# Five unrolled batch loops of an eight-batch cross-attention kernel become loops that run on the engines

## The chip, the cores and the metric

The kernel runs on one core of one Trainium2 chip. The metric is the device time of one execution in microseconds (us), and the median of several executions is compared.

## The reference

Eight batches of 256 tokens with 1024 features go through one block of cross-attention with 32 heads of 32 features. Keys and values are both the context itself, split into heads; only the query has a weight matrix.

```python
mu = jnp.mean(hidden_states, axis=-1, keepdims=True)
var = jnp.var(hidden_states, axis=-1, keepdims=True)
x = (hidden_states - mu) * jax.lax.rsqrt(var + LN_EPS) * ln_gamma + ln_beta
Q = _split_heads(x @ Wq.T)
K = _split_heads(memory_keys)
V = _split_heads(memory_values)
scores = jnp.einsum('bhsd,bhtd->bhst', Q, K) * scale
scores = jnp.where(mask, scores, -jnp.inf)
probs = jax.nn.softmax(scores, axis=-1)
attn = jnp.einsum('bhst,bhtd->bhsd', probs, V)
out = attn.reshape(B, S, HIDDEN) @ Wout.T
return residual + out
```

## The kernel before

Each of the five engines has its own instruction stream, written by hand: SyncE (SP) issues all DMAs, GpSimd (POOL) scales and shifts the normalised input, TensorE (PE) multiplies and transposes, ScalarE (ACT) takes exponentials and splits values into a high and a low fp16 part, VectorE (DVE) takes row maxima, low parts and the layernorm. They meet only in semaphores that count upward over the whole kernel. A wait for batch b is therefore a threshold that depends on b, as in `sum_done >= b * STEPS + n - 1` (line 406).

A setup stage transposes and splits both weight matrices (`wq_transposes`, `wo_transposes`) and prepares batch 0. Then each engine runs `iteration(b, ...)` eight times. One iteration has two halves. The S half has 16 steps (`STEPS`, n = 0 to 15): `scores_s` makes scores with query rows on the partitions, DVE takes their negated maxima (`max_step`, line 706), ACT exponentiates and sums them (`row_sums`, line 560). Between the steps PE transposes the next batch's input and context (`z_transposes`, `k_transposes`) and does the output product of the batch before (`o_matmuls`, line 394). From maxima and sums DVE makes the logarithm of each row's sum (`lse_half`, `lse_rows`, lines 711 to 737). The T half has 8 groups g: `scores_t` makes the scores transposed (line 436), ACT exponentiates them (line 577), `probs_times_v` multiplies by the values (line 448), and the rest of the time PE does the next batch's query product (`q_matmuls`, line 369).

SP refills stacked copies of keys and queries (`fill_k_stack`, `fill_q_stack`: twelve DMAs each per half of the heads, lines 152 and 171). `q_stack` for h = 0 of the next batch has to be there when its first step begins (the wait at lines 403 and 404).

Nothing is scheduled by a compiler: the order is that of the Python code. Where a loop over batches stands in Python, the program holds one copy of the body for each batch, and every threshold and address is a constant. `known(b, n)` leaves out waits that only the first batch would make void.

Of the kernel before, what the change touches and what calls it, by code (L numbers as in the profile page):

```python
# [15 lines left out]
B, S, D = 8, 256, 1024  # L16
# [29 lines left out]
def xattn(nc, x, ctx_in, mask, wq, wout, gamma, beta, out):  # L46
    es = ExitStack()
    with es:
# [85 lines left out]
        def _(sp):  # L134
# [55 lines left out]
            def iteration(b, pb, first, last, more):  # L190

                if not first and not last:
                    sp.wait_ge(pv_ready, b * G)
                    load_c(b + 1, 1 - pb)
                if not first:
                    sp.wait_ge(q_lo, b * FILLS + 4)
                    fill_q_stack(1)
                    store_out(b - 1, 0)
                    load_res(b - 1, 2)
                    store_out(b - 1, 1)  # L200
                    load_res(b - 1, 3)
                if not last:
                    fill_k_stack(b + 1, 1 - pb, 0)
                if more:
                    sp.wait_ge(zt_ready, (b + 2) * FILLS)
                    load_x(b + 2)
                if not first:
                    store_out(b - 1, 2)
                fill_l_rows(b, 0)
                fill_l_rows(b, 1)  # L210

                if not first:
                    store_out(b - 1, 3)
                if not last:
                    fill_k_stack(b + 1, 1 - pb, 1)
                load_res(b, 0)
                if not last:
                    sp.wait_ge(q_lo, (b + 1) * FILLS + 2)
                load_res(b, 1)
                if not last:  # L220
                    sp.wait_ge(t_ready, b * STEPS + STEPS // 2)
                    fill_q_stack(0)
# [36 lines left out]
                sp.wait_ge(q_lo, 2 * h + 2)  # L259
                fill_q_stack(h)  # L260
            iteration(0, 0, True, False, True)
            for b in range(1, 5, 2):
                iteration(b, 1, False, False, True)
                iteration(b + 1, 0, False, False, True)
            iteration(5, 1, False, False, True)
# [11 lines left out]
        @block.gpsimd  # L277
        def _(pool):
            pool.memset(ident[:], 0.0).then_inc(ident0, 1)
            pool.wait_ge(ident0, 1)  # L280
            pool.affine_select(out=ident[:], in_=ident[:], compare_op=ALU.not_equal, fill=1.0, base=0,
                               pattern=[[-1, P]], channel_multiplier=1).then_inc(ident_ok, 1)

            def scale_and_shift(a):
                for st in range(ST):
                    pool.wait_ge(norm_done, a * ST + st + 1)
                    pool.tensor_tensor(x_nat[:, st], x_nat[:, st], gamma_b[:], ALU.mult).then_inc(gamma_done, 1)  # L287
                    pool.wait_ge(gamma_done, a * ST + st + 1)
                    pool.tensor_tensor(x_nat[:, st], x_nat[:, st], beta_b[:], ALU.add).then_inc(z_done, 1)  # L289

            pool.wait_ge(gb_in, 2 * DMA)
            scale_and_shift(0)
            for a in range(1, B):
                scale_and_shift(a)

        @block.tensor
        def _(pe):
# [213 lines left out]
                wo_transposes(2 * m + 1)  # L511
            pe.wait_ge(row_in, (1 + L_ROWS) * DMA)
            iteration(0, 0, True, False)
            for b in range(1, B - 1, 2):
                iteration(b, 1, False, False)
                iteration(b + 1, 0, False, False)
            iteration(B - 1, 1, False, True)
# [3 lines left out]
        def _(act):  # L521
# [63 lines left out]
            def iteration(b, first, last):  # L585
                for n in range(STEPS):
                    if not last:
                        if n in Z_STEPS:
                            z_split(b + 1, Z_STEPS.index(n))
                        if n in K_STEPS:  # L590
                            k_split(b + 1, K_STEPS.index(n))
                    if first and n == Q_STEP_FIRST:
                        q_split(b + 1, 0)
                    row_sums(b, n)
                    if n == STEPS // 2:
                        ln_sums(b, 0)
                    if n == STEPS // 2 + 1:
                        exp_ln(b, 0)
                ln_sums(b, 1)
                exp_ln(b, 1)  # L600
                splits = Q_SPLITS_FIRST if first else Q_SPLITS
                for g in range(G):
                    if not last and g in splits:
                        q_split(b + 1, splits.index(g))
                    exp_step(b, 2 * g, first)
                    exp_step(b, 2 * g + 1, first)
                    if g >= 2:
                        att_split(b, g - 2, first)
                att_split(b, G - 2, first)
                if not last:  # L610
                    q_split(b + 1, 3)
                att_split(b, G - 1, first)
# [12 lines left out]
                wo_split(2 * m)  # L625
                wo_split(2 * m + 1)
            iteration(0, True, False)
            for b in range(1, B - 1):
                iteration(b, False, False)
            iteration(B - 1, False, True)  # L630

# [1 line left out]
        def _(dve):  # L633
# [193 lines left out]
                        normalise(1, st)  # L827
            iteration(0, True, False, True)
            iteration(1, False, False, True)
            for b in range(2, B - 2):  # L830
                iteration(b, False, False, True)
            iteration(B - 2, False, False, False)
            iteration(B - 1, False, True, False)
# [24 lines left out]
```

## Time and profile before

| | |
|---|---|
| median of 3 executions | 630.89 us (626.77, 630.89, 630.9) |
| the profiled execution | 630.9 us, of which 629.1 us is the span of the trace |
| mean granted TensorE clock | 0.986 of full speed |
| busy: PE, ACT, DVE, POOL | 93%, 73%, 60%, 13% of the span |
| instructions recorded | 12,713 |

Times in a trace count from the start of its span. PE means matrix products, PEld the loads of their weights, which overlap them; SPq is the DMA issuing of SyncE. Waits, register instructions and branches are not shown as busy time.

### The profile page before, as it was taken

What the parts mean: (1) busy time and instruction counts of PE and PEld (TensorE: products, weight loads), DVE (VectorE), ACT (ScalarE), POOL (GpSimd) and SP (SyncE); (2) the same over time, 40 slices, a digit from 0 to 9 for tenths busy, and PEclk for the clock granted to TensorE, in tenths of its full rate; (3) what the DMA queues carried; (4) which work ended last, traced back from release to release, by engine and by line L of the source; (5) the groups of instructions that cost most, each with busy time, mean ns of one, the idle gap of its engine ahead of it and who ended that gap; (6) DMA issues with size and microseconds to landing.
All of it is one profiled execution on the core that took longest, in us unless ns stands there. A gap on an engine that the chain in (4) does not pass through costs nothing.

```text
span 629.1 us, 12713 instructions
## 1 busy us (share of the span) xinstructions
PE 583.6 (93%) x4768; PEld 394.2 (63%) x4768; DVE 380.1 (60%) x813; ACT 457.0 (73%) x1377; POOL 80.7 (13%) x38
## 2 busy tenths in 40 slices
PE   3698597999999999999999999999999999998897
PEld 3587365665776558765776567665776567644443
DVE  6857677468663795368654785378654782278211
ACT  2633889789856986689767986689767985699740
POOL 2405000410023000600032000600041000000000
PEclk9899789999999999999999999999999999999899
DMA  8769212452424332443334252343244232321202
GB/s 339 263 214 196 68 34 87 109 146 85 120 73 121 113 104 102 118 118 98 107 111 123 72 162 57 107 118 108 96 117 128 66 100 56 98 52 67 71 2 101
DMA packets 37023, 69.65 MB, mean 111 GB/s; under 512 B 8833, under 2 KB 10081, under 8 KB 36962
## 3 DMA queue, kind: packets, MB, share of 16 engines
q1 hardware_dynamic: 36962, 68.84, 36.9%
q8 instruction: 38, 0.62, 0.5%
q14 instruction: 23, 0.19, 0.1%
HBM read 34.61 MB, written 8.39 MB: 68 GB/s over the span
## 4 chain that ended last, share of the span: by engine, by line
PE 66%; DVE 12%; ACT 11%; SPq 4%; issue 3%; DMA 3%; DVEq 0%
PE mm L369 20%; PE mm L394 17%; PE pv L448 10%; PE score L436 9%; ACT score L560 9%; PE score L412 6%; DVE nmax L706 5%; SPq L152 2%; PE pv L334 2%; DMA x_nat<-in_x 2%; DVE o_buf L748 1%; PE pv L349 1%; ACT probs L577 1%; SPq L171 1%; PE score L305 1%
## 5 line engine op out<-in xcount | busy, mean ns | idle before, releaser
L560 ACT ACTIVATE score<-score,nmax 128x256 f32<-128x256 f32 x512 | 231.7, 475 | 16.3 <-DVE nmax L706 15.5
L706 DVE TENSOR_REDUCE nmax<-score 128x2 f32<-128x512 f32 x256 | 163.9, 684 | 46.2 <-PE score L412 45.7
L369 PE MATMUL mm<-zT,wqT 128*128 128x256 f16 x1536 | 185.1, 274 | 2.0 <-DVE zT L657 2.0
L394 PE MATMUL mm<-woT,aT 128*128 128x512 f16 x768 | 183.6, 379 | 1.5 <-DVE o_buf L748 1.5
L577 ACT ACTIVATE probs<-score 128x1024 f32<-128x1024 f32 x128 | 123.9, 1022 | 73.3 <-PE score L436 73.0
L369 PEld LDWEIGHTS mm<-zT,wqT 128*128 128x128 f16 x1536 | 150.1, 98 | 23.6 <-issue 2.9
L394 PEld LDWEIGHTS mm<-woT,aT 128*128 128x128 f16 x768 | 74.7, 98 | 73.1 <-DVE o_buf L748 4.4
L560 ACT ACTIVATION_READ_ACCUMULATOR score<-score,nmax 128x1 f32 x512 | 120.5, 235 | 0.0
L741 DVE TENSOR_TENSOR aT<-pv,aT 128x256 f16<-128x256 f32 x64 | 26.9, 423 | 114.6 <-ACT aT L583 113.8
L412 PE MATMUL score<-k_stack,q_stack 97*128 97x256 f16 x512 | 78.8, 277 | 17.0 <-ACT score L560 13.9
L287 POOL TENSOR_TENSOR x_nat<-x_nat,gamma_b 128x1024 f32<-128x1024 f32 x16 | 42.7, 2666 | 391.8 <-DVE x_nat L697 391.8
L412 PEld LDWEIGHTS score<-k_stack,q_stack 97*128 97x128 f16 x512 | 47.3, 98 | 53.6 <-ACT score L560 26.7
L436 PE MATMUL score<-q_stack,k_stack 100*128 100x256 f16 x512 | 68.4, 275 | 2.9 <-ACT probs L577 1.1
L448 PE MATMUL pv<-probs,ctx_sb 128*32 128x256 f32 x1024 | 69.4, 389 | 0.9 <-DVE aT L741 0.6
L436 PEld LDWEIGHTS score<-q_stack,k_stack 100*128 100x128 f16 x512 | 45.5, 98 | 30.4 <-issue 18.1
L448 PEld LDWEIGHTS pv<-probs,ctx_sb 128*32 128x32 f32 x1024 | 27.5, 110 | 26.0 <-ACT probs L577 8.0
L289 POOL TENSOR_TENSOR x_nat<-x_nat,beta_b 128x1024 f32<-128x1024 f32 x16 | 37.7, 2355 | 1.3
L748 DVE SCALAR_TENSOR_TENSOR o_buf<-mm,res 128x512 f32<-128x512 f32 x32 | 21.8, 680 | 17.3 <-PE mm L394 17.3
L583 ACT ACTIVATE aT<-pv 128x256 f16<-128x256 f32 x64 | 24.8, 391 | 9.0 <-PE pv L448 9.0
L662 DVE SCALAR_TENSOR_TENSOR qT<-mm,qT 128x512 f16<-128x512 f32 x32 | 22.1, 690 | 14.2 <-ACT qT L552 13.7
L552 ACT ACTIVATE qT<-mm 128x512 f16<-128x512 f32 x32 | 19.5, 610 | 14.4 <-PE mm L369 14.4
L546 ACT ACTIVATE zT<-pv 128x512 f16<-128x512 f32 x32 | 19.2, 602 | 8.1 <-PE pv L334 8.1
(46 smaller groups left out, 327.2 us busy)
## 6 DMA issues: line engine op xcount, KB each, us to landing
k_stack<-kT SPq DMA_DIRECT2D x192, 64.0 KB, 2.0
q_stack<-qT SPq DMA_DIRECT2D x192, 64.0 KB, 2.1
x_nat<-in_x SPq DMA_DIRECT2D x8, 1024.0 KB, 5.5
ctx_sb<-in_ctx SPq DMA_DIRECT2D x8, 1024.0 KB, 6.5
res<-in_x SPq DMA_DIRECT2D x32, 256.0 KB, 3.1
out<-o_buf SPq DMA_DIRECT2D x32, 256.0 KB, 2.1
probs<-in_L_xattn_Wq SPq DMA_DIRECT2D x8, 512.0 KB, 7.0
probs<-in_L_xattn_Wout SPq DMA_DIRECT2D x8, 512.0 KB, 5.8
```

The lines of the kernel that those rows point to most:

```text
L287: pool.tensor_tensor(x_nat[:, st], x_nat[:, st], gamma_b[:], ALU.mult).then_inc(gamma_done, 1)
L289: pool.tensor_tensor(x_nat[:, st], x_nat[:, st], beta_b[:], ALU.add).then_inc(z_done, 1)
L369: last = pe.matmul(mm[i % 2][:, m2 * S:(m2 + 1) * S], wqT[:, wp, k, m * P:(m + 1) * P], zT[:, zp, k, :], start=(v2 == 0), stop=(v2 == KT * ...
L394: last = pe.matmul(mm[i % 2][:], aT[:, ap, k, st * P:(st + 1) * P], woT[:, wp, k, nh * 512:(nh + 1) * 512], start=(v == 0), stop=(v == O_M ...
L412: last = pe.matmul(score[n % 2][:, j, :], q_stack[0:S_ROWS, h, j, gl, st * P:(st + 1) * P], k_stack[0:S_ROWS, pb, h, j, gl, :], start=True ...
L436: last = pe.matmul(score[n % 2][:, j, :], k_stack[0:T_ROWS, pb, h, j, gl, tt * P:(tt + 1) * P], q_stack[0:T_ROWS, h, j, gl, :], start=True ...
L448: last = pe.matmul(pv[g % 2][DH * j:DH * (j + 1), 0, :], ctx_sb[:, pb, tt, g * P + DH * j:g * P + DH * (j + 1)], probs[:, g % 2, tt, j, :] ...
L560: last = act.activation(score[n % 2][:, j, :], score[n % 2][:, j, :], ACT.Exp, bias=nmax[:, st, h, j, gl:gl + 1], accum_out=sums[:, st, h, ...
L577: act.activation(probs[:, g % 2, tt], score[n % 2][:], ACT.Exp).then_inc(exp_done, 1)
L706: dve.tensor_reduce(nmax[:, st, h, at, gl], score[n % 2][:, at, :], AX.X, ALU.max, negate=True).then_inc(max_done, 1)
L741: dve.tensor_tensor(aT[:, 1, g, :], pv[g % 2][:, 0, :], aT[:, 0, g, :], ALU.subtract).then_inc(a_lo, 1)
L748: dve.scalar_tensor_tensor(out=o_buf[:, i % 2, :], in0=mm[i % 2][:], scalar=1.0 / W_SCALE, in1=res[:, i % 2, :], op0=ALU.mult, op1=ALU.add ...
```

## The change

In each of the five streams the Python `for` around the middle batches becomes a `Fori`, a loop in the program itself whose index is kept in a register.

```diff
@@ SyncE
-            for b in range(1, 5, 2):
+            with sp.Fori(1, 5, 2) as b:
                 iteration(b, 1, False, False, True)
                 iteration(b + 1, 0, False, False, True)
@@ GpSimd
-            for a in range(1, B):
+            with pool.Fori(1, B) as a:
                 scale_and_shift(a)
@@ TensorE
-            for b in range(1, B - 1, 2):
+            with pe.Fori(1, B - 1, 2) as b:
                 iteration(b, 1, False, False)
                 iteration(b + 1, 0, False, False)
@@ ScalarE
-            for b in range(1, B - 1):
+            with act.Fori(1, B - 1) as b:
                 iteration(b, False, False)
@@ VectorE
-            for b in range(2, B - 2):
+            with dve.Fori(2, B - 2) as b:
                 iteration(b, False, False, True)
```

The bodies are passed through this often: SP 2 times (two batches each), POOL 7, PE 3 (two batches each), ACT 6, DVE 4. So the jump back to the top of a body is taken once on SP, six times on POOL, twice on PE, five times on ACT and three times on DVE. The batches outside the loops stay as they were. Data instructions keep their number and order. Inside a body each threshold that depends on b is computed by register instructions (REGISTER_ALU, and ISA for several register operations in one), and so are the addresses of DMAs that touch x, the context, the output and the mask row of a batch. One body of PE holds 1032 matrix instructions, 69 REGISTER_ALU, 22 ISA and 10 pure waits; one of ACT 104 ACTIVATE, 61 REGISTER_ALU and 6 ISA; one of DVE 97 data instructions, 54 REGISTER_ALU and 15 ISA; one of SP 132 DMAs, 11 REGISTER_ALU and 28 ISA.

On PE, where batch 2 ends and batch 3 begins. Before, in a row:

```order
L448 MATMUL pv<-probs,ctx_sb 32x256 [waits a_lo,exp_done]
L448 MATMUL pv<-probs,ctx_sb 32x256 x7
L412 MATMUL score<-k_stack,q_stack 128x256 [waits exp_done,q_in0,k_in0]
L412 MATMUL score<-k_stack,q_stack 128x256 x3
L334 MATMUL pv<-ident,x_nat 128x128 [waits a_lo,z_done]
L334 MATMUL pv<-ident,x_nat 128x128 x3
```

Now, the last rows of the body:

```order
L445 REGISTER_ALU [waits exp_done]
L448 MATMUL pv<-probs,ctx_sb 32x256 [waits a_lo]
L448 MATMUL pv<-probs,ctx_sb 32x256 x7
L514 REGISTER_ALU
L514 COMPARE_AND_BRANCH
```

and, at the top of the body, to which it jumps:

```order
L514 ISA
L404 ISA [waits k_in0]
L408 ISA [waits q_in0]
L412 MATMUL score<-k_stack,q_stack 128x256 [waits exp_done]
L412 MATMUL score<-k_stack,q_stack 128x256 x3
L323 ISA
L331 ISA [waits z_done]
L334 MATMUL pv<-ident,x_nat 128x128 [waits a_lo]
```

A register instruction, a branch, and three ISA instructions now lie between the last product of one batch and the first scores of the next.

On ACT, in the S half. Before:

```order
L546 ACTIVATE zT<-pv 128x512 [waits zt_ready]
L560 ACTIVATE score,sums<-score,nmax 128x256 [waits max_done]
L560 ACTIVATE score,sums<-score,nmax 128x256
L560 ACTIVATE score,sums<-score,nmax 128x256 [waits max_done]
L560 ACTIVATE score,sums<-score,nmax 128x256
```

Now:

```order
L543 REGISTER_ALU
L546 ACTIVATE zT<-pv 128x512 [waits zt_ready]
L559 REGISTER_ALU
L560 ACTIVATE score,sums<-score,nmax 128x256 [waits max_done]
L560 ACTIVATE score,sums<-score,nmax 128x256
L559 REGISTER_ALU
L560 ACTIVATE score,sums<-score,nmax 128x256 [waits max_done]
L560 ACTIVATE score,sums<-score,nmax 128x256
```

Two or three register instructions stand in each step, each ahead of the instruction that waits.

On SP, in the T half, between the last `l_rows` DMAs and the refill of `q_stack`. Before:

```order
L177 DMA q_stack<-l_rows 1x16x256 x2
L188 DMA out<-o_buf 128x512 [waits o_done]
L152 DMA k_stack<-kT 32x1024 [waits k_in1,k_lo]
L152 DMA k_stack<-kT 32x1024 x11
L156 DMA k_stack<-k_stack 1x16x256
L183 DMA res<-in_x 128x512
L183 DMA res<-in_x 128x512 [waits q_lo]
L171 DMA q_stack<-qT 32x1024 [waits t_ready]
```

Now:

```order
L186 REGISTER_ALU
L188 DMA out<-o_buf 128x512 [waits o_done]
L160 REGISTER_ALU
L152 DMA k_stack<-kT 32x1024 [waits k_in1,k_lo]
L152 DMA k_stack<-kT 32x1024 x11
L156 DMA k_stack<-k_stack 1x16x256
L183 ISA
L183 DMA res<-in_x 128x512
L183 ISA [waits q_lo]
L183 DMA res<-in_x 128x512
L221 ISA
L171 DMA q_stack<-qT 32x1024 [waits t_ready]
```

Five register instructions are added there, and the out, mask and two res DMAs take their addresses from registers.

## Rows read from the trace of the kernel before

**Rows 1.** The page: busy us (share of the span) xinstructions of each engine.

```profile
PE 583.6 (93%) x4768; PEld 394.2 (63%) x4768; DVE 380.1 (60%) x813; ACT 457.0 (73%) x1377; POOL 80.7 (13%) x38
```

**Rows 2.** Stretches of one iteration: us, PE, PEld, DVE, ACT, POOL busy, PEclk, DMA.

```profile
131.40:201.30 69.90, 68.86 (x582) 46.99 (x581) 44.32 (x97) 54.91 (x169) 9.89 (x4) 1.00 0.37 107
...
411.00:480.90 69.90, 68.86 (x582) 47.01 (x581) 44.34 (x97) 54.93 (x169) 9.89 (x4) 1.00 0.37 108
```

**Rows 3.** PE in order of time, two places of an S half: start, us, what.

```profile
216.91 0.39 PE L394 MATMUL mm<-woT,aT 128*128 128x512 f16 x1 [0.25 <-DVE o_buf L748]
...
234.81 0.61 PE L412 MATMUL score<-k_stack,q_stack 97*128 97x256 f16 x4 [0.79 <-ACT score L560]
```

**Rows 4.** PE in order of time where batch 1 ends and batch 2 begins.

```profile
198.67 1.26 PE L369 MATMUL mm<-zT,wqT 128*128 128x256 f16 x10
199.86 1.07 PE L448 MATMUL pv<-probs,ctx_sb 128*32 128x256 f32 x16
200.87 0.61 PE L412 MATMUL score<-k_stack,q_stack 97*128 97x256 f16 x4
```

**Rows 5.** ACT in order of time at the same place and in two S steps.

```profile
196.24 1.94 ACT L577 ACTIVATE probs<-score 128x1024 f32<-128x1024 f32 x2 [1.51 <-PE score L436]
...
201.00 0.38 ACT L583 ACTIVATE aT<-pv 128x256 f16<-128x256 f32 x1 [0.43 <-PE pv L448]
201.95 0.60 ACT L546 ACTIVATE zT<-pv 128x512 f16<-128x512 f32 x1 [0.57 <-PE pv L334]
...
204.34 0.60 ACT L546 ACTIVATE zT<-pv 128x512 f16<-128x512 f32 x1
204.83 0.45 ACT L560 ACTIVATE score<-score,nmax 128x256 f32<-128x256 f32 x1
...
205.28 0.45 ACT L560 ACTIVATE score<-score,nmax 128x256 f32<-128x256 f32 x1
...
206.73 0.60 ACT L546 ACTIVATE zT<-pv 128x512 f16<-128x512 f32 x1
```

**Rows 6.** The page's DMA queues that load instructions: packets, MB, share of 16 engines.

```profile
q8 instruction: 38, 0.62, 0.5%
q14 instruction: 23, 0.19, 0.1%
```

**Rows 7.** The page's DMA issues: count, KB each, median us to landing.

```profile
q_stack<-qT SPq DMA_DIRECT2D x192, 64.0 KB, 2.1
...
q_stack<-l_rows SPq DMA_DIRECT2D x48, 8.0 KB, 2.0
```

**Rows 8.** DVE in order of time near the end of an S half.

```profile
226.75 0.18 DVE L713 TENSOR_TENSOR lse_t<-nmax,ln_s 128x32 f32<-128x32 f32 x1
...
230.71 0.41 DVE L731 SCALAR_TENSOR_TENSOR l_rest<-l_rows,pv 16x256 f32<-16x256 f16 x1
231.15 0.28 DVE L733 CAST l_rows<-l_rest 16x256 f16<-16x256 f32 x1
```

**Rows 9.** SP's DMA issues in order of time, from the last `l_rows` of a batch.

```profile
175.39 1.77 SPq L177 DMA_DIRECT2D q_stack<-l_rows  x3
177.20 0.58 SPq L188 DMA_DIRECT2D out<-o_buf  x1
177.88 8.49 SPq L152 DMA_DIRECT2D k_stack<-kT  x12
186.41 0.59 SPq L156 DMA_DIRECT2D k_stack<-k_stack  x1
187.05 1.06 SPq L183 DMA_DIRECT2D res<-in_x  x2
188.15 8.42 SPq L171 DMA_DIRECT2D q_stack<-qT  x12
201.00 0.38 SPq L139 DMA_DIRECT2D ctx_sb<-in_ctx  x1
```

## The prediction, made before the changed kernel ran

> **What bounds the kernel now.** First I read the busy shares: PE is busy for 93% of the span, ACT for 73%, DVE for 60% [rows 1]. A share is an average, so the second view is a table of stretches, each one iteration long. Every middle iteration takes 69.90 us, and in each PE is busy for 68.86 us at its full clock of 2.4 GHz [rows 2]. The third view is PE's own timeline with its waits. In a whole iteration it waits twice for another engine, 0.25 us for DVE's residual add and 0.79 us for ACT's sums at the end of the S half [rows 3]; everywhere else its groups follow each other without a hole, also from one batch to the next (product at 199.86, scores of the next batch at 200.87) [rows 4]. So in the middle batches, the ones that change, PE is the bound, with some 1 us of slack in 69.9. Whatever delays PE's next instruction there is paid in full; whatever delays another engine is free up to that engine's slack.
>
> **What the change can act on.** No data instruction goes or comes, so what moves is control: (a) jumps back, (b) register instructions, (c) DMAs with computed addresses, (d) less program to load. The profiled execution took 630.9 us, 1.8 us more than its span and the same as the median of three, so I add to 630.9. A difference under about 1%, 6.3 us here, is one that a measurement of this kernel can hardly tell from none.
>
> **(a) The jumps.** Two queues carry instructions: q8 moved 38 packets in 0.62 MB, q14 moved 23 in 0.19 MB [rows 6]. PE has 4768 products and as many weight loads [rows 1] and 175 pure waits, 9711 instructions, and 0.62 MB over them is 64 bytes each: q8 is PE's, 16.3 KB or some 256 instructions a packet. The program is not resident; it arrives in pieces while it runs. A body of PE is two batches, 2 x 582 products and loads [rows 2] and a hundred control instructions, about 2430 instructions or 155 KB, more than nine packets. I take it that its top has to be fetched again when the branch at its end is taken, twice.
>
> What a fetch costs: no row shows one that something waits for. The nearest are small DMAs, 2.0 us from issue to landing [rows 7], and a packet's own time: 0.5% of 16 engines' 629.1 us over 38 packets is 1.3 us [rows 6]. The floor is 2.0 us; the sum, 3.3 us, is what I take, since those DMAs are in small packets and this is one of 16 KB; the ceiling is 4.6 us, if a packet of PE's own that was already under way has to end first.
>
> What hides it: the stream reaches the jump before PE has worked off what is queued. The last thing that holds the stream up is the wait for the exponentials, which end at 196.24 + 1.94 = 198.18 [rows 5]. Behind it stand 16 pairs of load and product. PE executes them in 1.01 us [rows 4], and I assume that they are issued no slower, so by 199.2. The queued work lasts until 200.87 [rows 4]. The cover is 1.7 us.
>
> What else stands in the row: one register instruction and the branch ahead of the fetch, three ISA ahead of the first scores. No row times one. From below the nearest is the gap between two issues of SP, 187.05 to 188.15 less 1.06, 0.04 us [rows 9]; from above the shortest whole DMA issue, 0.38 us [rows 9]. I take 0.1 us, nearer to the gap, as neither moves data. The next scores start at 199.2 + 0.2 + 3.3 + 0.3 = 203.0 instead of 200.9: 2.1 us late, twice, **+4.3 us**. With the floors it is 199.2 + 2.0 + 0.2 = 201.4, 0.5 us each and +1.1; with the ceilings 199.2 + 4.6 + 1.9 = 205.7, 4.8 us each and +9.6. The jump into the body at its first entry goes to the next address, which would be on its way in any case; if it also starts a fetch, it adds one more such term, 2.1 us.
>
> The Trainium skill (Runtime: NRT & Kernel Launch, "Instruction fetch mechanics") says that TensorE's instruction memory holds 128 KiB and the others' 32 KiB, in which code is loaded ahead in order, and that a taken branch to a target outside of it stalls for a fetch. The 16.3 KB packets agree with its block of 16 KiB; no row here shows the stall. The Trainium skill (Advanced Engine Details and Errata, "Control Flow Timing") gives 51 and 108 ns for branches; with that alone and no fetch, (a) would be nothing, since 1.7 us cover it.
>
> The other engines jump too, ACT five times. ACT's stream is last held up when the last scores come, before 196.24, and has six instructions to queue; its next work is the split at 201.95 [rows 5]. Its packets are half as large, so 2.0 us and a fraction: hidden behind 5 us. DVE is no later. SP jumps once, after its refill ends at 188.15 + 8.42 = 196.57, and issues nothing before 201.00 [rows 9]: hidden. POOL is idle for most of an iteration. If their streams did not run ahead, ACT's five jumps would cost about 2.4 us each; that goes into a rival.
>
> **(b) Register instructions.** PE gains 91 in two batches, of which about twenty stand where a pure wait stood. At 0.1 us that is 4 us of sequencing an iteration, beside 582 pairs that need little: free as long as the stream is ahead. DVE gains 69 an iteration. The row that counts is its chain at the end of the S half, since PE's 0.79 us wait hangs on it. There dependent instructions start 0.03 us after the one they wait for (230.71 + 0.41, then 231.15) [rows 8]: the waiting one must have been ready, its predecessors decoded. So a register instruction ahead of it is decoded in time, and I take **0**. For ACT the same; its step of z_transposes is the tightest, 2.39 us from 204.34 to 206.73, of which 0.49 + 4 x 0.45 = 2.29 is work [rows 5]. If register instructions were served between the work, 2 or 3 of them at 0.1 would use up that 0.1 us and more.
>
> **(c) SP.** From 175.39 to 196.57 SP issues without a pause, and the last DMA lands 2.1 us later, at 198.7 [rows 7, 9]. PE wants `q_stack` at 200.87 [rows 4]: slack 2.2 us. Five register instructions are 0.5 us; four DMAs take addresses from registers, from 0 to one further whole issue each (0.38 to 0.58 us [rows 9]), since the nearest row of such work is an issue itself. I take 0.1 each. 0.9 us is below the slack: **0**. At the ceiling, 5 x 0.38 + 2.0 = 3.9, it would be 1.7 us late in each of SP's four looped batches.
>
> **(d) Less to load** is worth nothing: in the middle iterations PE waits for no DMA, and PE's body is fetched on each pass anyway.
>
> Sum: 630.9 + 4.3 = **635.2 us**; from 632.0 to 640.5 by (a)'s ends, 642.6 with the first entry.
>
> **The rivals.** *The jump is free* (0.20). The top of the body is kept, or the stream is further ahead than 1.7 us. For it: branches alone are cheap by every row. Against it: 155 KB in a program that is loaded in pieces. Time 630.9, with at most half a us for ISA.
>
> *SP becomes late* (0.12), slower. The mechanism is (c): DMAs with computed addresses hold SP up, `q_stack` comes after PE wants it. It decides from 2.2 us of added issue between 175.39 and 200.87. With 1.7 us a batch over four batches it is +6.8 beside (a): 642.0; with 0.7 a batch, 638.0.
>
> *Streams do not run ahead of register waits* (0.10), slower: a wait against a register holds the stream, and each register instruction falls between the work. DVE has 14 of them from `lse_t` at 226.75 to the maxima behind `l_rows`, +1.4 us an iteration in four of them, 5.6; ACT is late by 0.1 to 0.2 in 16 steps of six iterations, about 14 if PE cannot absorb it; ACT's jumps 5 x 2.4 = 12, partly the same time. I put it at 650. Rows 8 speak against it for constant waits; of register waits no row tells.
>
> *Faster by over 1%* (0.03): code packets that get out of the way of data. I find no wait in the middle that it could shorten.
>
> **How the numbers follow.** The forecast has 0.55. Its upper quarter lies above 637.2, so slower by over 1% is 0.14 from it, 0.09 from the SP case and 0.10 from the streams: 0.33. Faster is 0.03, the same 0.64. The range must take in the free jump from below and the SP case and the first entry from above; leaving out the streams and the faster case, 0.13, it goes from 629.5 to 645.0.
>
> **What would show it.** In the changed profile: a hole on PE of about 2 us with no releaser, or "issue", before L412 where the body starts again, at about 271 and 413, and none at 131 (the entry), 201 or 343 (middle of the body); all other boundaries as now. The packets of q8 stay near 38, those of q14 fall or stay if small bodies are kept. ACT steps of 2.39 us and DVE gaps of 0.03 us stay. SP's refill of `q_stack` ends no more than 1 us later. I am wrong if PE waits for `q_stack` DMAs at the start of batches, if gaps appear between DVE's `l_rows` instructions, or if there is no hole at the jumps.

## The result: 3.3% slower, and the profile after

| | before | changed |
|---|---|---|
| median, us (lowest to highest, runs) | 630.1 (626.77 to 630.9, 4) | 650.74 (645.79 to 653.34, 4) |
| profiled execution, us (span) | 630.9 (629.1) | 647.76 (646.0) |

The ratio is 1.033, with a 95% interval from 1.025 to 1.041. The time lies 15.5 us above the forecast of 635.2 and 5.7 us above the upper end of the range, 645.0. The medians differ by 20.6 us, the two profiled spans by 16.9 us.

The page first: busy time and instruction counts of PE, the two queues that carry instructions (packets, MB, share of 16 engines), and the shares of the chain that ended last.

```profile
PE 586.4 (91%) x4768; PEld 394.7 (61%) x4768; DVE 378.4 (59%) x813; ACT 457.5 (71%) x1377; POOL 80.8 (13%) x38
...
q8 instruction: 44, 0.72, 0.5%
q14 instruction: 14, 0.11, 0.1%
...
PE 65%; DVE 10%; ACT 10%; issue 6%; DMA 4%; SPq 4%; DVEq 0%
```

As many products as in [rows 1], and PE is busy for only 2.8 us longer. q8, which is PE's, brings six packets more than in [rows 6] although the program is shorter, and q14 brings nine less. "issue", time in which an engine waited for nothing that the profile shows, has 6% of the chain. In the kernel before it had 3%:

```profile
PE 66%; DVE 12%; ACT 11%; SPq 4%; issue 3%; DMA 3%; DVEq 0%
```

The table of stretches finds where the time went. Its columns are those of [rows 2].

```profile
130.00:200.00 70.00, 68.97 (x583) 47.05 (x581) 44.41 (x98) 55.06 (x169) 9.89 (x4) 1.00 0.38 107
...
270.00:345.00 75.00, 68.11 (x535) 46.32 (x536) 42.47 (x93) 52.36 (x163) 9.89 (x4) 0.93 0.35 99
345.00:415.00 70.00, 68.97 (x584) 47.12 (x582) 44.45 (x97) 55.05 (x170) 9.89 (x4) 1.00 0.39 108
415.00:490.00 75.00, 66.87 (x530) 44.59 (x528) 43.90 (x96) 51.90 (x165) 7.18 (x3) 0.93 0.33 94
```

From 130 to 200 and from 345 to 415 an iteration is what it was: 583 and 584 products in 70 us at full clock, beside 582 in 69.90 us in [rows 2]. The two stretches behind a jump back fit only 535 and 530 products into 75 us, and their granted clock is 0.93. These are the places where PE's `Fori` jumps to the top of its body.

PE in order of time shows them: first the entry into the loop, then the boundary in the middle of the body, then the first jump.

```profile
127.96 1.07 PE L448 MATMUL pv<-probs,ctx_sb 128*32 128x256 f32 x16
128.99 0.61 PE L412 MATMUL score<-k_stack,q_stack 97*128 97x256 f16 x4
...
197.89 1.07 PE L448 MATMUL pv<-probs,ctx_sb 128*32 128x256 f32 x16
198.89 0.61 PE L412 MATMUL score<-k_stack,q_stack 97*128 97x256 f16 x4
...
213.23 1.46 PE L394 MATMUL mm<-woT,aT 128*128 128x512 f16 x6
...
267.79 1.07 PE L448 MATMUL pv<-probs,ctx_sb 128*32 128x256 f32 x16
271.82 0.39 PE L412 MATMUL score<-k_stack,q_stack 97*128 97x256 f16 x1 [2.96 <-issue]
276.25 0.82 PE L412 MATMUL score<-k_stack,q_stack 97*128 97x256 f16 x3 [4.03 <-issue]
276.86 1.06 PE L334 MATMUL pv<-ident,x_nat 128*128 128x128 f32 x4
277.71 3.19 PE L394 MATMUL mm<-woT,aT 128*128 128x512 f16 x7
...
293.13 1.46 PE L394 MATMUL mm<-woT,aT 128*128 128x512 f16 x6
```

The entry and the middle of the body have no hole, as in [rows 4]. The jump has two: 2.96 us ahead of the first product of the scores, and 4.03 us more behind that one product. From the last `pv` to the same group of `o_matmuls` it is 197.89 to 213.23, 15.34 us, without a jump and 267.79 to 293.13, 25.34 us, with one. **A jump costs 10.0 us.** The second costs 10.2: from one 0.79 us wait at the end of an S half to the next, the iteration that holds it takes 80.1 us (382.63 to 462.74) in place of 69.9. The two make 20.2 us, which answers to the 20.6 us of the medians. The profiled spans differ by 16.9 only. This execution reached its loop 2.0 us earlier, at 128.99 where one iteration before the 200.87 of [rows 4] is 131.0; that is in the setup, which has no loop. And the stretch from the last of those waits to the end is 1.3 us shorter; the kernel before had 3.4 us of half clock there, from 587.26, and this execution none.

The chain of waits that ended last has the same two holes at the second jump:

```profile
418.66 2.87 issue
421.52 0.31 PE score L412
421.84 4.22 issue
```

Two short stretches of the DMA view, 268.8 to 270.3 and 273.5 to 274.8, hold one packet of q8 each, one per hole:

```profile
q8 instruction: 1, 0.02, 4.4%
...
q8 instruction: 1, 0.02, 5.1%
```

By its start in the trace the first packet begins at 268.88, just as PE runs dry at 268.86 (271.82 less 2.96), and takes 4.4% of 16 engines' 1.5 us, 1.06 us. The second begins at 273.61, 4.7 us later.

The last 3 us of the ten are the clock. The columns are those of the table of stretches again: the two holes with the one product between them, then what follows.

```profile
268.79:276.20 7.41, 0.46 (x5) 0.10 (x1) 0.85 (x2) 0.39 (x1) 0.00 (x0) 0.68 0.70 217
276.20:281.70 5.50, 5.45 (x19) 3.15 (x20) 1.29 (x2) 2.43 (x9) 0.00 (x0) 0.50 0.21 51
281.70:291.70 10.00, 10.00 (x62) 6.00 (x61) 8.30 (x14) 9.17 (x36) 0.00 (x0) 1.00 0.00 0
```

PE had been idle for 2.6 us when the granted clock fell to 1.2 GHz, at 271.46, and it came back to 2.4 GHz at 281.70. PE worked at half clock from 276.25 on: seven products of `o_matmuls` took 3.19 us there, where six take 1.46 us at full clock. The holes are 6.99 us of the ten, slow products the other 3.0. At the second jump the clock fell at 421.64, 3.0 us after PE ran dry and 0.1 us after the one product had begun; it came back at 431.88.

ACT, DVE and SP in order of time show what else was forecast:

```profile
202.36 0.60 ACT L546 ACTIVATE zT<-pv 128x512 f16<-128x512 f32 x1
...
204.75 0.60 ACT L546 ACTIVATE zT<-pv 128x512 f16<-128x512 f32 x1
```

```profile
228.73 0.41 DVE L731 SCALAR_TENSOR_TENSOR l_rest<-l_rows,pv 16x256 f32<-16x256 f16 x1
229.17 0.28 DVE L733 CAST l_rows<-l_rest 16x256 f16<-16x256 f32 x1
```

```profile
173.41 1.77 SPq L177 DMA_DIRECT2D q_stack<-l_rows  x3
...
186.29 8.52 SPq L171 DMA_DIRECT2D q_stack<-qT  x12
```

ACT's step is 2.39 us as in [rows 5], DVE's gap 0.03 us as in [rows 8]. SP's refill ends 21.40 us after its first `l_rows`, where [rows 9] give 21.18: 0.2 us later.

### The profile page after: what moved, and what is told of

Its sections match the earlier page's. It is cut to its first block, busy times and chain, and to the rows that moved or that the text cites. A ratio compares the mean times of both kernels' runs of the same rounds, so it can differ in the third digit from the quotient of the medians.

```text
span 646.0 us, 13668 instructions
## 1 busy us (share of the span) xinstructions
PE 586.4 (91%) x4768; PEld 394.7 (61%) x4768; DVE 378.4 (59%) x813; ACT 457.5 (71%) x1377; POOL 80.8 (13%) x38
## 4 chain that ended last, share of the span: by engine, by line
PE 65%; DVE 10%; ACT 10%; issue 6%; DMA 4%; SPq 4%; DVEq 0%
PE mm L369 20%; PE mm L394 17%; PE pv L448 10%; PE score L436 9%; ACT score L560 8%; PE score L412 6%; DVE nmax L706 4%; SPq L152 2%; PE pv L334 2%; DMA x_nat<-in_x 2%; DVE o_buf L748 1%; PE pv L349 1%; ACT probs L577 1%; SPq L171 1%; DMA probs<-in_L_xattn_Wq 1%
## 5 line engine op out<-in xcount | busy, mean ns | idle before, releaser
L394 PE MATMUL mm<-woT,aT 128*128 128x512 f16 x768 | 186.6, 384 | 1.5 <-DVE o_buf L748 1.5
L412 PE MATMUL score<-k_stack,q_stack 97*128 97x256 f16 x512 | 81.0, 281 | 31.0 <-issue 14.1
L448 PEld LDWEIGHTS pv<-probs,ctx_sb 128*32 128x32 f32 x1024 | 27.3, 109 | 25.5 <-issue 13.6
```

The costliest lines, as they stand in the source:

```text
L394: last = pe.matmul(mm[i % 2][:], aT[:, ap, k, st * P:(st + 1) * P], woT[:, wp, k, nh * 512:(nh + 1) * 512], start=(v == 0), stop=(v == O_M ...
L412: last = pe.matmul(score[n % 2][:, j, :], q_stack[0:S_ROWS, h, j, gl, st * P:(st + 1) * P], k_stack[0:S_ROWS, pb, h, j, gl, :], start=True ...
L448: last = pe.matmul(pv[g % 2][DH * j:DH * (j + 1), 0, :], ctx_sb[:, pb, tt, g * P + DH * j:g * P + DH * (j + 1)], probs[:, g % 2, tt, j, :] ...
```

## The experiments

The theories at the start. **A**: all of it is PE's jump back, whose target has to be fetched again because the body, 2422 instructions or 155 KB, isn't kept. **B**: the other engines' loops, with their register instructions and computed addresses, have a share. **C**: a taken jump of PE costs this by itself, however long the body. For the second hole, **A1**: the program comes in packets of 256 instructions, and a border between two lies just behind the top of the body, so that the first packet holds only the last few instructions ahead of it.

### PE's loop alone

The kernel before, with one change:

```diff
-            for b in range(1, B - 1, 2):
+            with pe.Fori(1, B - 1, 2) as b:
```

> Only TensorE's loop over the batches is a loop in the program; the four others are unrolled as before. Theory A (the whole cost is TensorE's two jumps back, whose target has to be fetched): as the fully changed kernel, 646 to 652 us, with two holes of about 3 and 4 us before the first scores at the top of the body, twice. Theory B (register instructions and jumps on ScalarE, VectorE and SyncE carry part of it): clearly less than the changed kernel, 635 to 642 us.

Measured: 650.79 us (648.8 to 652.86), ratio 1.033 (1.029 to 1.037) against 631.15. PE at the first jump:

```profile
273.93 0.38 PE L412 MATMUL score<-k_stack,q_stack 97*128 97x256 f16 x1 [2.72 <-issue]
278.49 0.82 PE L412 MATMUL score<-k_stack,q_stack 97*128 97x256 f16 x3 [4.18 <-issue]
```

The whole loss is there with all other engines unrolled, in the same two holes, as A has it (646 to 652 us).

### All loops but PE's

The changed kernel with PE's loop written out again:

```diff
-            with pe.Fori(1, B - 1, 2) as b:
+            for b in range(1, B - 1, 2):
```

> The loops of SyncE, GpSimd, ScalarE and VectorE are loops in the program, TensorE's is unrolled. Theory A (only TensorE's jumps cost): within 2 us of the kernel before, 628 to 632 us, iterations of 69.9 us. Theory B (register work elsewhere costs): 636 us or more, with iterations longer than 69.9 us.

Measured: 630.88 us (629.06 to 632.88, 10 runs), ratio 1.000 (0.998 to 1.002). A stretch of one iteration, with the columns of [rows 2]:

```profile
410.00:480.00 70.00, 68.97 (x582) 47.05 (x581) 44.65 (x98) 54.96 (x169) 9.89 (x4) 1.00 0.37 107
```

B has fallen: the four other loops cost nothing that ten runs can tell. Their bodies are kept, as far as q14 shows: from 250 to 510 us q14 brings 2 packets here, and 10 in the kernel of the first experiment, where these engines are unrolled.

### PE's body moved by ten instructions

The changed kernel, with twenty waits on a semaphore that has long been reached ahead of PE's first iteration. They are built as ten instructions, two waits each, and move the body by 640 bytes:

```diff
+            for _ in range(20):
+                pe.wait_ge(ident_ok, 1)
             iteration(0, 0, True, False)
```

> The changed kernel with ten pure waits that are met already, in TensorE's stream ahead of batch 0, which shift its loop body by 640 bytes. In the changed kernel one product of the first scores stands between the two holes; at 64 bytes an instruction and 256 in a packet that reads as a packet border two instructions behind the first weight load. Theory A1 (the second hole is a second fetch, since the border of a packet lies right behind the top): with the top moved just behind a border, the second hole goes at both jumps, the first of about 3 us stays, and the time falls by 8 to 13 us to 638 to 643 us. Theory A2 (the second hole is something else: a DMA that PE waits for, a cold start): both holes stay, 648 to 652 us.

Measured: 637.11 us (636.18 to 638.05), ratio 1.011 (1.008 to 1.014): 13.6 us less than the changed kernel. PE at its two jumps, then a stretch behind the first:

```profile
268.52 1.07 PE L448 MATMUL pv<-probs,ctx_sb 128*32 128x256 f32 x16
272.53 0.97 PE L412 MATMUL score<-k_stack,q_stack 97*128 97x256 f16 x4 [2.94 <-issue]
...
413.43 1.07 PE L448 MATMUL pv<-probs,ctx_sb 128*32 128x256 f32 x16
417.17 0.61 PE L412 MATMUL score<-k_stack,q_stack 97*128 97x256 f16 x4 [2.68 <-issue]
```

```profile
272.50:276.00 3.50, 3.47 (x13) 2.17 (x14) 1.29 (x2) 1.60 (x6) 0.00 (x0) 0.52 0.92 316
```

The second hole is gone at both jumps, and with it most of the half clock: about 3.4 us at 1.2 GHz behind the first jump, none behind the second, where the scores take 0.61 us at once. Measured from wait to wait as above, the two iterations with a jump are 4.7 and 3.2 us longer than 69.9, and 7.9 us together lie within the 5 to 9 us of the ratio's interval. A1 holds; the time is a little under the 638 to 643 us that it expected. In the changed kernel 5 instructions of the body were executed before the second hole: three ISA, one load, one product. So the border is placed by the hole, right behind them, and not by a count alone. 1726 of PE's instructions stand ahead of the body, and 1726 + 5 is not a multiple of 256, so the packets are not counted from the first of these. But from the border so placed the count gives the border of every other layout, and this run and two below bear it out.

### A PE body of 109 KB

The changed kernel leaves the low-order passes of `q_matmuls` and `o_matmuls` out but for the last product of each (its output is coarser), so that the body has 1702 instructions, 109 KB:

```diff
+                    if p and v2 != KT * 3 - 1:
+                        continue
...
+                    if p and v != O_MM - 1:
+                        continue
```

> The changed kernel with most products of the two low-order passes of the query and output products left out, so that TensorE's body has some 1450 instructions (93 KB) instead of 2422 (155 KB); it computes those two products less exactly. Theory A (the body is fetched again because it is longer than what TensorE keeps, 128 KiB by the Trainium skill, Runtime: NRT & Kernel Launch, Instruction fetch mechanics): no hole at the two jumps and fewer instruction packets than the executed instructions would fill, about 13 instead of 22. Theory C (any jump back on TensorE starts a fetch, however short the body): holes of 3 us or more at both jumps and some 24 packets.

Measured: 580.46 us in one run; only the jumps and packets count here. The page's PE and q8, then PE at the second jump:

```profile
PE 439.1 (76%) x3328; PEld 267.3 (46%) x3328; DVE 379.0 (66%) x813; ACT 451.2 (78%) x1377; POOL 80.8 (14%) x38
...
q8 instruction: 14, 0.23, 0.2%
```

```profile
384.18 1.07 PE L452 MATMUL pv<-probs,ctx_sb 128*32 128x256 f32 x16 [0.53 <-DVE aT L745]
385.18 0.61 PE L416 MATMUL score<-k_stack,q_stack 97*128 97x256 f16 x4
```

The expectation's 1450 instructions and 93 KB are too low, since they count a matrix instruction of `probs_times_v` as one load and one product, where the trace shows two of each and the 2422 of the changed kernel count two. The page has 3328 products and as many loads in place of 4768, 180 fewer of each per batch. So a body of two batches is 720 instructions shorter, 1702 in place of 2422.

The scores follow the last `pv` without a hole, and from 250 to 510 us q8 brings no packet at all. PE is busy for only 76% of this span and often waits for others. At the first jump it stands for 1.55 us, until 256.46, and where it leaves the loop for 2.98 us, until 509.62. Both times the last DMA of `q_stack` lands 0.1 us before (256.34 and 509.53), and no packet comes, so these are waits for SP. The jump itself costs nothing, so C has fallen; what costs is the fetch, and a body of 109 KB is kept where one of 155 KB isn't. q8 has 14 packets, where 13 had been expected for a kept body and 24 for one that is fetched again. The rule of the Trainium skill (Runtime: NRT & Kernel Launch, "Instruction fetch mechanics") that TensorE holds 128 KiB of instructions agrees with both. Its other rule there, that a branch outside of a window of two pages stalls, doesn't hold for PE here: this body is over six packets long and is jumped back through without a packet, and the measurement decides.

### The jump moved into the S half's last products

At the border between batches the last work is 16 pairs of load and product of some 62 ns each. Here the body is rotated, so that the jump stands behind the S half, where 46 products of `q_matmuls` take 5.2 us. The loop then has two passes and one jump, as batches 5 and 6 are written out. The ten extra instructions are kept. Of the fetch there are two theories. **D**: the stream stands until PE has done what is queued, and the hole is a whole fetch. **L**: the stream leads by what is queued, and these 5.2 us cover the fetch.

```diff
-            with pe.Fori(1, B - 1, 2) as b:
-                iteration(b, 1, False, False)
-                iteration(b + 1, 0, False, False)
+            s_half(1, 1, False, False)
+            with pe.Fori(1, 5, 2) as b:
+                t_half(b, 1, False, False)
+                s_half(b + 1, 0, False, False)
+                t_half(b + 1, 0, False, False)
+                s_half(b + 2, 1, False, False)
+            t_half(5, 1, False, False)
+            iteration(6, 0, False, False)
```

> TensorE's loop is cut at another place: its body begins with a T half and ends with an S half, so that the jump back stands behind 46 products of the query (5.0 us of work, 34 of them behind no wait of their own), and it is taken once; batches 5 and 6 are unrolled on TensorE, the ten waits of the shifted version keep the top just behind a packet's border. The work and its order stay. Both theories have one fetch. Theory D (the fetch begins only when TensorE has worked off what it was given, so nothing hides it): one hole of 2.7 to 3.0 us before the scores of a T half, at about 310 us, and a time 3 us above the kernel before, 633 to 635 us. Theory L (the stream reaches the jump ahead of the work and the fetch runs under it, as my prediction had it): with 3 us or more of queued work no hole over 0.5 us, and the time of before, 630 to 632 us.

Measured: 631.77 us (629.4 to 635.0, 10 runs), ratio 1.002 (0.999 to 1.005) against 631.69. PE at the jump, then the stretch from 308.7 to 310.0 of the DMA view:

```profile
304.63 5.19 PE L369 MATMUL mm<-zT,wqT 128*128 128x256 f16 x46
311.41 1.04 PE L436 MATMUL score<-q_stack,k_stack 100*128 100x256 f16 x8 [1.59 <-issue]
```

```profile
q8 instruction: 1, 0.02, 4.6%
```

The hole is 1.59 us, neither a whole fetch nor nearly nothing, so D and L both miss, though the time lies where L had it. The packet begins at 308.82, 1.0 us before PE runs dry at 309.82. The stream is ahead of PE, but by one microsecond and not by the five that these products last. From the packet's start to the first product it is 2.59 us here, 2.94 in the changed kernel, 2.86 and 2.71 in the kernel with the moved body.

The time can't be told from that of the kernel before, but the trace can: the iteration with the jump is 1.8 us longer than 69.9, and the one behind it 0.5 us, most of it a 0.3 us wait for an `l_rows` DMA.

### The top 30 instructions ahead of a border

A set of 456 waits, 228 instructions, brings the next border to some thirty instructions behind the top. The setup is longer with them (666.2 us in one run); only the holes count.

```diff
+            for _ in range(456):
+                pe.wait_ge(ident_ok, 1)
             iteration(0, 0, True, False)
```

> The changed kernel with 228 met waits ahead of batch 0 on TensorE, so that some 30 instructions (15 loads and products, about 2.4 us of work) stand between the top of the body and the next packet's border. The waits themselves may delay the start by some us, so only the holes count. If the next packet is asked for at once when the first has landed: no second hole. If it is asked for some time later, as the start of the second hole's end in the changed kernel suggests (4.4 us after the first product): a second hole of about 2 us behind the first 15 products.

The chain of waits at the first jump:

```profile
292.19 2.83 issue
...
296.90 2.13 PE mm L394 x5
299.04 1.02 issue
```

The second hole moves back to where the border is and shrinks from 4.0 to 1.0 us, at the second jump as well; about 2 had been expected. The second packet starts 5.4 us after the first here and 4.6 us at the second jump, 2.5 and 1.5 us after the first product, so it doesn't follow the first at once. In the kernel with the moved body, where the next border is some 250 instructions away, it starts 5.4 and 5.0 us after the first. So the distance doesn't follow the border's place.

### The context load moved out of the way

SP's 1 MB load of `ctx_sb` is issued at 269.08 in the changed kernel, just behind the start of the first packet, and shares the DMA engines with the second. Here it is moved behind half of the refill of `q_stack`:

```diff
+                if not first:
+                    sp.wait_ge(q_lo, b * FILLS + 4)
+                    fill_q_stack(1)
                 if not first and not last:
                     sp.wait_ge(pv_ready, b * G)
                     load_c(b + 1, 1 - pb)
                 if not first:
-                    sp.wait_ge(q_lo, b * FILLS + 4)
-                    fill_q_stack(1)
                     store_out(b - 1, 0)
```

> The changed kernel with one order changed on SyncE: the 1 MB load of the next context is issued behind the refill of q_stack instead of ahead of it, some 8.6 us later, so that it does not run while TensorE fetches at its jump. Theory M (the second hole of 4.0 us is longer than the first because the packet shares the DMA engines with that load): the second hole falls to 3 us or less. Theory N (the two fetches are a fixed time apart whatever the DMA engines do): it stays at 3.7 to 4.2 us. The later load may delay the context's transposes in each batch, so the whole time says nothing.

Measured: 645.47 us in one run, against 650.74 for the changed kernel on another chip. PE at the first jump (lines are one higher):

```profile
274.83 0.39 PE L413 MATMUL score<-k_stack,q_stack 97*128 97x256 f16 x1 [2.74 <-issue]
278.15 0.82 PE L413 MATMUL score<-k_stack,q_stack 97*128 97x256 f16 x3 [2.92 <-issue]
```

The second hole falls from 4.03 to 2.92 us (4.22 to 2.77 at the other jump), and the two packets start 3.15 us apart in place of 4.7. M holds: a good microsecond of each second hole goes with that load, and the rest is a second fetch. The packet itself is not slower beside the load (1.06 and 1.16 us, and 1.41 and 0.96 without it); it starts later. By which way the load delays it is not shown, and the order of SP's other DMAs changed with it, in one run.

### The rotated body, with a border behind its top

The rotated kernel without the waits ahead of it puts the border two instructions behind the body's top:

```diff
-            for _ in range(20):
-                pe.wait_ge(ident_ok, 1)
```

> The rotated body without the ten waits. By the count of 64-byte instructions, and the border found with the changed and the shifted kernel, the packet's border now lies two instructions behind the top, both of them register instructions. If the border rule holds in this second layout too: a fetch for the two register instructions and a second one, about 3.1 us behind the first, before any product can start, so one hole of about 1.6 + 3.1 = 4.7 us at about 310 us instead of the 1.59 us of the rotated body with the waits. If the place of the border has nothing to do with it: 1.6 us again.

Measured: 637.65 us in one run, 632.48 for the kernel before beside it.

```profile
315.03 1.89 PE L436 MATMUL score<-q_stack,k_stack 100*128 100x256 f16 x8 [4.57 <-issue]
```

One hole of 4.57 us, with 4.7 expected: no product lies ahead of the border, so both fetches stand in one hole, and their packets start 3.1 us apart. The 3.0 us between 1.59 and 4.57 are the price of the border, and half clock follows again (the eight scores take 1.89 us instead of 1.04). The iteration with the jump is 7.7 us longer than 69.9 here, where it was 1.8 with the waits.

## Why the prediction was wrong

**The bound**: right. PE is the bound of the middle iterations, and what delays its next instruction is paid in full: 10.0 and 10.2 us per jump, 20.2 in the sum, 20.6 in the medians.

**(a), the mechanism**: right. The top of the body is fetched again when the branch at its end is taken, twice; the entry at 128.99 and the middle of the body are free.

**(a), the sum, is the step that failed.** It put 2.1 us on a jump, and 10.0 were measured. The terms:

| us per jump | forecast | measured |
|---|---|---|
| first hole | 2.1 | 2.96, 2.87 |
| second hole | 0 | 4.03, 4.22 |
| products at half clock | 0 | 3.0 |

- *The cover of 1.7 us* was not there. The forecast had the jump reached 1.5 us before PE runs dry; the packet starts as PE runs dry, 0.02 and 0.05 us after it. It had assumed that loads and products are issued no slower than PE executes them. The 3.6 us from jump to first product, fetch and ISA together, were 2.94 from the packet's start. This 0.7 us makes good for nearly half of the missing cover, so the first hole is 0.9 us above the forecast.
- *One fetch per jump* was the large error. The forecast had itself worked out that PE's program comes in packets of 256 instructions, and did not ask where in a packet the top of the body lies. It lies five instructions ahead of a border, and the next packet comes 4.7 us after the first. Moving the body by ten instructions takes this away.
- *A stop of PE costs only itself* was assumed without being said. PE's granted clock fell to half at the first hole and stayed there for 10.24 us, in which PE worked for 5.8 us. With the second hole gone it did not fall at a hole of 2.68 us, and at one of 2.94 it was at half for 3.4 us.

The ceiling of (a), 4.8 us a jump, rested on one packet that has to end first. It had to hold a second fetch, and so the range was too low as well.

**(b)** register instructions 0, **(c)** SP inside its slack, and **(d)** less code 0: right, together within 0.2% of nothing (ratio 1.000, 0.998 to 1.002). SP's issue became 0.2 us longer, where 0.9 was allowed. The rival of streams that don't run ahead of register waits has fallen; its 650 us are near the measured time by coincidence, since its gaps on DVE and ACT don't exist. The free jump is wrong for this body and right for one of 109 KB. SP is not late: from 150 us on PE waits once for a `q_stack` DMA, 0.9 us in the last batch, and does so in the kernel before too.

**What would show it**: the holes came at 271 and 421, not 413, since the first jump's loss lies between. q8 has 44 packets, not near 38: three more per jump. q14 fell to 14, since small bodies are kept.

**Still open**: why the stream gets only about 1 us ahead of PE where 5 us of products are queued, and not ahead at all at the end of a batch; why the second packet starts no sooner than 3.1 us after the first, and how the large load makes that 4.6 to 5.4; and what decides whether the granted clock falls at a hole of 2.7 to 3.2 us. The longest body that PE keeps lies between 109 and 155 KB and was not looked for. A version that beats the unrolled kernel wasn't found; the best with a loop on PE, the rotated one, can't be told from it.

## What to carry to other kernels

A hardware loop on PE costs nothing at its jumps if its body is kept (109 KB here, in a kernel that PE does not bound) and is fetched anew at each jump if it is too long (155 KB here). Where it must be long, put the jump behind the longest products and count where the packet borders fall: a shift of the body by ten instructions was worth 13.6 us here, and rotation together with the shift, with one jump in place of two, left nothing that the medians can tell. When a short stop is costed on PE, ask also what the granted clock does behind it and which large DMAs run at that moment.

## What the runs showed of the hardware

- From the start of the packet that holds a jump's target to the first product it takes 2.6 to 3.2 us, at all eleven jumps where no border follows before the first product. The packet itself takes 0.9 to 1.4 us of that.
- The packet behind it starts 3.1 to 3.3 us after the first where no 1 MB load is issued at the jump (the two rotated kernels and the one with the load moved), and 4.6 to 5.4 us after it where one is (eight jumps).
- ACT's, DVE's, SP's and POOL's loops, with register waits and computed addresses, cost nothing measurable over ten runs, at a PE that is the bound.
- In the changed kernel PE's granted clock fell to 1.2 GHz 2.6 and 3.0 us after PE had run dry, and was back at 2.4 GHz 10.24 us later, at both jumps.
